# Transfers regrouped between the queues of SyncE and ScalarE, and GpSimd's step turned round, in an attention and convolution kernel

## The edit

- Three of the ten `vt` transfers are issued by ScalarE, in even steps between the first and the second value eviction. The other seven stay with SyncE.
- ScalarE's six band transfers of odd steps, until now issued between the second value eviction and the exponential, are split: four before the second eviction, two after the exponential.
- The store of `x1` is issued by ScalarE at the end of its step.
- GpSimd's step begins with `an` of pair s; the low half `a_s` is that of pair s, the rows `xn` those of pair s+2, and the squares those of pair s-6, in the same step.

```diff
 # SyncE
-                            for t in range(TILES):
+                            for t in range(TILES - 3):
...
-                            if valid(i, u, -6):
-                                slot, it = place(i, u, -6)
-                                sp.wait_ge(x1_done, s - 5)
-                                sp.dma_start(x1_d[bass.ds(2 * s - 12, 2)].rearrange("r w c -> w r c"), x1_s[:, slot]).then_inc(s_st[slot], 16)
 # ScalarE
-                        def load_bands(i, u):
+                        def load_bands(i, u, cut):
...
-                            for j in range(1, JT, 2):
+                            for j in range(1, JT, 2)[cut]:
...
+                        def load_values(i, u):
...
+                            act.wait_ge(vlo_done, 3 * s)
+                            for t in range(TILES - 3, TILES):
+                                j0, j1 = int(t == 0), JT - int(t == TILES - 1)
+                                p0 = TILES * j0 + t - 1
+                                act.dma_start(vt[K2 * j0:K2 * j1, half, t].rearrange("k r c -> k (r c)"),
...
                                 values_hi(i, u, 0)
-                                values_hi(i, u, 1)
+                            if u % 2 == 0 and valid(i, u, -1):
+                                after(act, y_done, least(i, s - 4))
+                                load_values(i, u)
                             if u % 2 == 1 and valid(i, u, -2):
                                 after(act, y_done, least(i, s - 4))
-                                load_bands(i, u)
+                                load_bands(i, u, slice(0, 4))
                             if valid(i, u, 0):
+                                values_hi(i, u, 1)
                                 act.wait_ge(d_done, 2 * s + 2)
                                 ep = e[:, u % 2].rearrange("p r x q -> p (r x q)")
                                 act.activation(ep, ep, ACT.Exp, scale=exp_scale[:, 0:1]).then_inc(e_done, 1)
+                            if u % 2 == 1 and valid(i, u, -2):
+                                load_bands(i, u, slice(4, 6))
...
+                            if valid(i, u, -6):
+                                slot, it = place(i, u, -6)
+                                act.wait_ge(x1_done, s - 5)
+                                act.dma_start(x1_d[bass.ds(2 * s - 12, 2)].rearrange("r w c -> w r c"), x1_s[:, slot]).then_inc(s_st[slot], 16)
 # GpSimd
-                            if valid(i, u, 1):
-                                slot, it = place(i, u, 1)
...
-                                pool.wait_ge(xf_done, s + 2)
-                                after(pool, v_done, 3 * s - 5)
-                            if valid(i, u, -1):
-                                pool.wait_ge(ahi_done, s)
-                                pool.tensor_tensor(a_rows((u - 1) % 4, 1), an[:].rearrange("p r q (j c) -> p r (q j) c", c=DH),
-                                                   a_rows((u - 1) % 4, 0), ALU.subtract).then_inc(alo_done, 1)
...
+                            if valid(i, u, 2):
+                                slot, it = place(i, u, 2)
...
+                                pool.wait_ge(xf_done, s + 3)
+                                after(pool, v_done, 3 * s - 2)
+                            if valid(i, u, 0):
+                                pool.wait_ge(ahi_done, s + 1)
+                                pool.tensor_tensor(a_rows(u, 1), an[:].rearrange("p r q (j c) -> p r (q j) c", c=DH),
+                                                   a_rows(u, 0), ALU.subtract).then_inc(alo_done, 1)
...
```

More of the change, by code:

```diff
@@ L606, in step @@
                                 load_bands(i, u)
-                            if valid(i, u, -6):
-                                slot, it = place(i, u, -6)
-                                sp.wait_ge(x1_done, s - 5)
-                                sp.dma_start(x1_d[bass.ds(2 * s - 12, 2)].rearrange("r w c -> w r c"), x1_s[:, slot]).then_inc(s_st[slot], 16)
                         run_steps(sp, step)
-                        for k in range(4):
-                            sp.wait_ge(s_st[k], 16 * IT)
                     @block.tensor
@@ L731, in load_bands @@
                             av = a_d[half].rearrange("(j t) (q c) -> j q t c", j=JT, q=K2)
-                            for j in range(1, JT, 2):
+                            for j in range(1, JT, 2)[cut]:
                                 act.dma_start(band[K2 * j:K2 * (j + 1), half, :, j:j + 3, :].rearrange("q t m c -> q t (m c)"),
                                              av[j]).then_inc(s_ra[half], 16)
+                        def load_values(i, u):
+                            s = 4 * i + u
+                            slot, it = place(i, u, -1)
+                            half = slot // 2
+                            act.wait_ge(vlo_done, 3 * s)
[3 more added lines that the diff above has]
+                                act.dma_start(vt[K2 * j0:K2 * j1, half, t].rearrange("k r c -> k (r c)"),
+                                             v_s[p0:p0 + TILES * (j1 - j0 - 1) + 1:TILES, half].rearrange("j q r c -> j q (r c)")
+                                             ).then_inc(s_rv[half], 16)
                         def values_hi(i, u, g):
@@ L780, in step @@
                                                ps_y[:].rearrange("p a (w r) -> p a r w", w=W)[:, :, 2:4, :], ACT.Copy).then_inc(carry_done, 1)
+                            if valid(i, u, -6):
+                                slot, it = place(i, u, -6)
+                                act.wait_ge(x1_done, s - 5)
+                                act.dma_start(x1_d[bass.ds(2 * s - 12, 2)].rearrange("r w c -> w r c"), x1_s[:, slot]).then_inc(s_st[slot], 16)
                         run_steps(act, step)
+                        for k in range(4):
+                            act.wait_ge(s_st[k], 16 * IT)
                     @block.vector
@@ L866, in step @@
                             s = 4 * i + u
-                            if valid(i, u, 1):
-                                slot, it = place(i, u, 1)
-                                rows = xn[:, :, 2 * slot:2 * slot + 2]
-                                xv = xf[:]
-                                pool.wait_ge(xf_done, s + 2)
-                                after(pool, v_done, 3 * s - 5)
-                            if valid(i, u, -1):
-                                pool.wait_ge(ahi_done, s)
-                                pool.tensor_tensor(a_rows((u - 1) % 4, 1), an[:].rearrange("p r q (j c) -> p r (q j) c", c=DH),
-                                                   a_rows((u - 1) % 4, 0), ALU.subtract).then_inc(alo_done, 1)
[L877 to L882, removed]
                             if valid(i, u, -7):
@@ L885, in step @@
                                 img = it // IPI
[L886 to L895, removed]
+                                sq_p = acc_sq[:, bass.ds(img, 1), :].rearrange("p a c -> p (a c)")
                                 pool.wait_ge(sq_done, 2 * (s - 6))
@@ L904, in step @@
                                 pool.tensor_tensor(sq_p, sq_p, x1_sq[:], ALU.add).then_inc(stat_done, 1)
+                            if valid(i, u, 2):
+                                slot, it = place(i, u, 2)
+                                rows = xn[:, :, 2 * slot:2 * slot + 2]
+                                xv = xf[:]
+                                pool.wait_ge(xf_done, s + 3)
[4 more added lines that the diff above has]
+                                                   a_rows(u, 0), ALU.subtract).then_inc(alo_done, 1)
+                            if valid(i, u, 2):
+                                pool.tensor_copy(rows[:, 0, :, TILES:TILES + W], xv).then_inc(xhi_done, 1)
+                                pool.wait_ge(xhi_done, s + 3)
+                                pool.tensor_tensor(rows[:, 1, :, TILES:TILES + W], xv, rows[:, 0, :, TILES:TILES + W],
+                                                   ALU.subtract).then_inc(xlo_done, 1)
+                                pool.wait_ge(xlo_done, s + 3)
+                            if valid(i, u, -6):
+                                slot, it = place(i, u, -6)
+                                img = it // IPI
+                                pool.wait_ge(x1_done, s - 5)
+                                after(pool, stat_done, s - 6)
+                                x1p = x1_s[:, slot].rearrange("p r c -> p (r c)")
+                                sum_p = acc_sum[:, bass.ds(img, 1), :].rearrange("p a c -> p (a c)")
+                                pool.tensor_tensor(x1_sq[:], x1p, x1p, ALU.mult).then_inc(sq_done, 1)
+                            if valid(i, u, 2):
+                                pool.tensor_copy(rows[:, :, :, 0:TILES - 1], rows[:, :, :, W + 1:W + TILES]).then_inc(ends_done, 1)
+                                pool.tensor_copy(rows[:, :, :, W + TILES + 1:XW], rows[:, :, :, TILES:2 * TILES - 1]).then_inc(ends_done, 1)
```

(2 more changed lines are left out.)

## What the kernel has to compute

```
# layer 0
att = softmax(einsum('bhwc,oc->bhwo', x, w_qkv).reshape(B, N, HEADS, 9, 9) * scale)
v   = einsum('pij,bnpj->bnpi', w_v, patches)
out = einsum('bhnpq,bhnqd->bhnpd', att, v)
y   = fold(out)                      # adds the nine shifted planes
x   = x + einsum('bhwc,oc->bhwo', y, w_proj)     # on _gn(x)
# layer 1
x   = x + conv3x3(sign(gamma * norm(_gn(x)) + beta), sign(W) * mean|W|)
```

## Baseline

| what | before |
| --- | --- |
| median time | 3141.99 us |
| profiled execution | 3160.86 us, span 3159.0 us |
| mean granted TensorE clock | 0.978 |
| TensorE busy | 2753.9 us (87%) |
| VectorE busy | 2358.8 us (75%) |
| GpSimd busy | 1915.8 us (61%) |
| ScalarE busy | 1457.1 us (46%) |

### Profiler output for the unedited kernel

One profiled execution on the slowest core, in us unless ns is written; L12 is line 12 of the kernel. 1 busy time (PEld: TensorE's weight loads), 2 busy tenths in 40 slices (PEclk: granted clock), 3 DMA queues, 4 the chain that ended last, 5 costly groups with the idle time before them and its releaser, 6 DMA issues. The chain is left out here.

```text
span 3159.0 us, 158994 instructions
## 1 busy us (share of the span) xinstructions
PE 2753.9 (87%) x64859; PEld 2476.2 (78%) x64859; DVE 2358.8 (75%) x3770; ACT 1457.1 (46%) x2220; POOL 1915.8 (61%) x2452
## 2 busy tenths in 40 slices
PE   7878999988999898998998989898989989678887
PEld 3368888887888888888888888887888888667777
DVE  9966777776777776777776777776777777399998
ACT  3445555554555554555554555554555555211211
POOL 2046666666666666666666666666666666345555
PEclk9989999999999999999999999999999999799999
DMA  6557777777777777777777777777777777466665
GB/s 233 211 150 212 217 219 223 219 214 209 217 217 217 217 217 207 216 216 218 212 215 205 218 216 219 218 217 209 212 213 218 215 213 220 119 166 174 176 177 158
DMA packets 629672, 650.84 MB, mean 206 GB/s; under 512 B 46560, under 2 KB 461220, under 8 KB 625064
## 3 DMA queue, kind: packets, MB, share of 16 engines
q1 hardware_dynamic: 553128, 602.74, 64.7%
q10 hardware_dynamic: 76032, 39.84, 5.2%
HBM read 188.34 MB, written 152.06 MB: 108 GB/s over the span
## 5 line engine op out<-in xcount | busy, mean ns | idle before, releaser
L641 PE MATMUL ps_v<-wv_h,xn 128*128 128x128 f16 x9216 | 915.4, 221 | 102.1 <-POOL xn L893 76.7
L675 PE MATMUL ps_y<-band,vt 117*64 117x45 f16 (+1 forms) x40960 | 869.5, 204 | 54.1 <-issue 50.5
L900 POOL TENSOR_TENSOR an<-e,ri 128x648 f32<-128x648 f32 x256 | 481.4, 1880 | 713.8 <-issue 556.9
L675 PEld LDWEIGHTS ps_y<-band,vt 117*64 117x64 f16 x40960 | 805.9, 117 | 120.5 <-issue 63.1
L743 ACT ACTIVATE v_s<-ps_v 128x768 f16<-128x768 f32 x768 | 618.7, 806 | 564.5 <-PE ps_v L641 563.2
L641 PEld LDWEIGHTS ps_v<-wv_h,xn 128*128 128x128 f16 x9216 | 741.1, 99 | 147.8 <-POOL xn L893 81.0
L641 PE MATMUL ps_v<-wv_l,xn 128*128 128x128 f16 x4608 | 822.6, 220 | 10.5 <-issue 10.5
L820 DVE TENSOR_TENSOR v_s<-ps_v,v_s 128x768 f16<-128x768 f32 x768 | 717.8, 949 | 99.6 <-ACT v_s L743 99.1
L793 DVE TENSOR_REDUCE mx<-ps_l 128x36 f32<-128x324 f32 x512 | 251.4, 491 | 314.2 <-PE ps_l L651 314.2
L641 PEld LDWEIGHTS ps_v<-wv_l,xn 128*128 128x128 f16 x4608 | 454.5, 99 | 31.5 <-issue 10.0
L875 POOL TENSOR_TENSOR a_s<-an,a_s 128x648 f16<-128x648 f32 x256 | 376.0, 1469 | 74.0 <-ACT a_s L775 72.6
(11 more groups left out here) (179 smaller groups left out, 3287.5 us busy)
## 6 DMA issues: line engine op xcount, KB each, us to landing
vt<-v_s SPq DMA_DIRECT2D x1024, 234.0 KB
a_scratch<-a_s SPq DMA_DIRECT2D x128, 648.0 KB, 5.8
vt<-v_s SPq DMA_DIRECT2D x256, 216.0 KB
band<-a_scratch SPq DMA_DIRECT2D x896, 50.6 KB
band<-a_scratch ACTq DMA_DIRECT2D x768, 50.6 KB
xc<-in_x SPq DMA_DIRECT2D x32, 1024.0 KB, 4.8
x_in<-in_x SPq DMA_DIRECT2D x256, 128.0 KB, 4.2
x_scratch<-x_s SPq DMA_DIRECT2D x256, 128.0 KB, 4.4
```

Of the source, the lines that this page charges most:

```text
L641: last = pe.matmul(ps_v[k][:, o:o + C], xn[:, a, row, TILES * dj:TILES * dj + W], wv[b][:, q * C:(q + 1) * C], start=n == 0, stop=n == 2)
L675: last = pe.matmul(o[:, col:col + hi - lo, r:r + 3], vt[0:KT, slot // 2, t, row, 64 * h:64 * h + 64], win[:, h, l, lo:hi, :], start=tile = ...
L900: pool.tensor_tensor(an[:], e[:, u % 2].rearrange("p r x q -> p r q x"), ri[:, u % 2].unsqueeze(2).to_broadcast([P, 2, K2, NPH]), ALU.mult ...
```

## Measured

The kernel now needs 3.7% more time.

The changed kernel takes 3259.35 us (median of 4 runs, 3249.9 to 3265.92) against 3143.18 us of the kernel before in the same comparison: 1.0369 of before, with an interval of 1.034 to 1.0399. It is slower by about 116 us.

The account below looks back on a forecast made before the run. TensorE was taken to set the pace; row waits (38 us), half the fold's (15) and half the band matmuls' (9), 62 us halved to 31, times 128/60 pairs, gave 66 us: 3142 - 66 = about 3075 us, range 3010 to 3145.

Parts of the forecast that it names:

- The odd step wins 2 us at the exponential: ScalarE, odd steps: four band issues (1.86 us) fall into the 2.36 us wait for the second value group; about 2 us won.
- The even step loses 0.3 us: ScalarE, even steps: three value issues of 0.87 us, 2.6 us in all, against a 2.36 us gap; 0.3 us lost.
- A late second eviction costs by the exponential: ScalarE: a held-back second eviction delays the exponential, which sums, `an`, rows and fold all follow; no separate size given.
- The store costs nothing, since it overlaps the carry copy: ScalarE, end of step: the 0.4 us issue of the store overlaps the carry copy.
- SyncE is relieved of 3.4 us a pair and its bands come earlier: SyncE: rid of 3.4 us in a pair of steps, so its band transfers come earlier.
- GpSimd's turned step changes nothing: GpSimd, steady state: same instructions and waits in the same order as before, so no change.
- The waits for rows and fold shrink: TensorE, attention stage, 60 pairs: the row wait counted whole (38 us) and half of the fold's (15 us) as gain.
- Halving the waits for "handing over": TensorE's waits: the 62 us counted over 60 pairs halved to 31 us, since waits hand over to each other.
- The strongest way to the other side: ScalarE, even steps: value issues far over 0.87 us delay second eviction and exponential; 0.3 us more a pair, 3180 us; slower 0.18.

## Afterwards

### Why the prediction was wrong

The forecast was 3075 us, a gain of 66 us; the kernel took 3259.35 us, a loss of about 116 us. The main cause is the three value transfers (`vt`) issued by ScalarE: alone they made the kernel 3.8% slower (3272.21 us), and taking just them out of the changed kernel won back 73 us (3186.63 us). About half of that goes by the place of the issues: as a block between the first and second value eviction they delay the second one in even steps, and with the issues one at a time in three places, all evictions of even steps on time, the kernel took 3228.34 us. The other half stayed, and its cause is open. The second cause is the store of `x1` by ScalarE, 1.4% alone and 2.7% on top of the split band issues (1.0125 against 0.9857).

The granted clock, 0.978 in the profile before and 0.968 in the one after, does not explain the loss. With the value transfers alone moved the kernel was as slow at 0.974, and the changed kernel without them was 73 us faster at 0.970 (medians of the runs).

- **The odd step wins 2 us at the exponential: right.** It moved from 5.26 to 3.46 us behind the first eviction. With nothing but the six band issues split in two groups the kernel took 3114.68 us against 3151.46 us before in that comparison, 37 us less (1.4% by the ratio); the forecast for the whole change was 66 us.
- **The even step loses 0.3 us: the step that failed.** It was worked out as three issues of 0.87 us against a gap of 2.36 us between the first two evictions. Both terms were wrong. The gap was read in an odd step; in even steps, where the issues went, the second eviction followed 1.38 us behind the first on the mean (1.13 us in a single step, with 0.33 us of idle time between them). And an issue did not keep its 0.87 us: three took 3.61 us on the mean. The second eviction went from 1.38 to 3.82 us, a loss of 2.4 us and not 0.3, with the exponential and all behind it.
- **A late second eviction costs by the exponential: incomplete.** VectorE's addition into `x1_s` stands behind the low half of the second value group, and the transposes and the third eviction wait for it. TensorE's wait for it was 188.8 us over the whole changed kernel; in the stretch from 1000 to 2200 us it was 84.6 us, 68.4 us of them in even steps. With the addition moved ahead of that low half the kernel took 3222.2 us, 37 us less, so this road carried about a third of the loss.
- **The store costs nothing, since it overlaps the carry copy: wrong in the sum, right in the row.** The issue of 0.41 us does lie under running activations, yet moving the store alone cost 1.4% (3190.74 us). With the band issues split as well, ScalarE's six band issues got longer, from 3.81 to 4.46 us a pair, the second eviction of odd steps went from 3.08 to 3.72 us, and TensorE's wait for the same addition from 23.7 to 60.5 us of 1200. How the store makes issues longer stays open; for the store alone no single wait carries the cost.
- **SyncE is relieved of 3.4 us a pair and its bands come earlier: the size was wrong, and nothing was seen to come of it.** The 3.4 us are three value issues of 0.87 us and two stores of 0.4 us. But all issues of SyncE took 16.65 us of a pair before and 15.19 us after, so the relief was 1.5 us: its remaining value issues took a median of 1172 ns in place of 871. Its band issues did begin earlier, a median of 0.3 us behind the first eviction of the odd step in place of 3.2. But its wait for TensorE at the top of a step rose from 45.2 to 216.6 us in 1200: what was freed turned into idle time.
- **GpSimd's turned step changes nothing: right.** Alone it measured 0.9998 of before (0.9972 to 1.0023).
- **The waits for rows and fold shrink: right, and no gain.** They went from 38.1 to 17.4 us of 1200 and from 29.9 us to nothing, while 84.6 us appeared ahead of the transposes. Halving the waits for "handing over" was too mild, as they handed over to a larger one.
- **The strongest way to the other side** named the first part of the mechanism, value issues longer than 0.87 us that hold back the second eviction and the exponential of even steps, and priced it at 0.3 us a pair. A pair of steps grew by 0.8 us. ScalarE's copy of `a_s` came 2.4 us later in even steps and 1.35 us sooner in odd ones.

That two engines issue at once may be part of it. The Trainium skill says in DMA: Bandwidth & Descriptors, section "Issuing engines are not separate DMA queues", that transfers issued by different engines run on the same 16 DMA engines, and that issuing from several at once only saves the issuing sequencer's time. The traces agree and add a price: the transfers themselves moved no faster (216 GB/s before, 207 GB/s after, 1000 to 2200 us), SyncE's saved time became idle, and many issues became longer. Standing beside an issue of the other engine is not enough for that. With ScalarE's three value issues one at a time, 168 of 175 ran beside a value issue of SyncE, and their median was 852 ns; in the block of the changed kernel the medians of the first, second and third were 884, 878 and 1458 ns. So it is the later issues of a block that were long.

How the place decides: the changed kernel took 1.0225 of before with the same three issues one at a time, 1.0369 with them in a block ahead of the second eviction, and 1.0568 with the block behind the exponential. One at a time, they still left the kernel 42 us over the one without them, which no eviction's delay in even steps explains (second and third stood at 2.00 and 4.89 us, and at 1.98 and 4.87 us without them).

### What to carry to other kernels

Price a moved issue in the step where it will stand, with the idle time of that very step: steps that look alike in the source can have quite different gaps. An engine whose evictions others wait for was a poor place for large transfers here, even at 46% busy. The engine they came from had waited for TensorE already before (45.2 us of 1200), and relieving it only made that wait longer (216.6 us). And before a delay is called harmless, read the programs of the engines behind it for what stands after the delayed item, since a program in order passes the delay to work that has nothing to do with it.

### What the runs showed of the hardware

An issue's duration is no constant of the transfer. A value transfer (234 KB in most cases) took 797 ns at the least and 871 ns in the median to issue on SyncE, and 1172 ns there once ScalarE issued three of them as well. On ScalarE it took 852 ns in the median when issued singly, and 1691 ns in a block behind the exponential (806 at least, 3387 at most); there the first of the block took 884 ns, the second 1757 and the third 2326. The small band transfers (50.6 KB) went from 359 to 594 ns on ScalarE merely by being issued earlier, before SyncE's value issues had ended.

An issue on ScalarE runs under the activation that started before it, but the next activation started only when the last issue was through: two value issues ended at 1502.35 us, and the eviction behind them started at 1502.55 us after 2.22 us of idle time.

Waits of TensorE for which the profile names no releaser mostly had a common sign. Over the eleven kernels traced, 1000 to 2200 us, 516 of 581 such waits ended 1.20 to 1.65 us after a 16 KB packet of the instruction queue was through, against 90 of 917 waits with a releaser named.
